# Swapped q and k of batches 1 to 3 by a lane shuffle instead of a projection, x of batch 1 loaded alone, regrouped zero products, and new orders on every engine

## The diff under test

`rope.b.1` is dropped from PE's list for batches 1 to 3. For these, VectorE's `rope.b.0` first shuffles the bank's lanes in pairs (i with i ^ 16 in each block of 32) into `rope_s`, then makes `rope_c`; a new GpSimd step `sin.b` multiplies `rope_s` by sin in place. Batch 0 keeps both projections. x of batch 1 has a load of its own ahead of the expert weights; x of batches 2 and 3 is loaded after the second piece of these weights instead of x of 1 to 3 after the first. The zero products go from 4 groups of 8 to 22 groups of 2 (32 to 44 products), ten of the groups between early steps of real work. All five orders are new; shown are their first lines and PE's last.

```diff
-WARM_PRODUCTS, WARM_COLS = 8, 256
+WARM_PRODUCTS, WARM_COLS = 2, 256
+SWAPPED_ON_PE = (0,)
+SWAP = [i ^ H for i in range(32)]
 PE_ORDER = """
-warm.0 warm.1 warm.2 warm.3 xnT.0 vg.0 rope.0.0 up.0 up.1 rope.0.1 gates_b.0.3 up.2 xnT.1 gates_b.0.0 vg.1 up.3
-rope.1.0 rope.1.1 gates_b.0.1 gates_b.0.4 up.4 up.5 xnT.2 gates_b.0.2 vg.2 up.6 up.7 rope.2.0 rope.2.1 up.8 up.9
-down.0 scan.0.0 scan.0.1 up.10 scan.0.2 up.11 scan.0.3 scan.0.4 down.1 down.2 scan.0.5 scan.0.6 down.3 scan.0.7
...
-down.36 down.37 down.38 wo.3 down.39
+warm.0 warm.1 warm.2 warm.3 warm.4 warm.5 warm.6 warm.7 warm.8 warm.9 warm.12 warm.10 xnT.0 warm.13 warm.11
+warm.14 warm.15 rope.0.0 rope.0.1 vg.0 warm.16 xnT.1 warm.17 up.0 up.1 vg.1 rope.1.0 gates_b.0.3 gates_b.0.0
+gates_b.0.1 up.2 warm.18 xnT.2 up.3 gates_b.0.4 warm.19 warm.20 gates_b.0.2 vg.2 up.4 up.5 rope.2.0 up.6 up.7
+warm.21 down.0 scan.0.0 scan.0.1 up.8 scan.0.2 down.1 scan.0.3 down.2 scan.0.4 scan.0.5 up.9 scan.0.6 scan.0.7
...
+down.32 wo.2 down.33 up.39 down.34 down.35 down.36 outT.3 down.37 down.38 down.39 wo.3
 DVE_ORDER = """
-norm.0.0 norm.0.1 gating.0.0 gating.0.1 split.0 gating.0.2 gating.0.3 norm.1.0 norm.1.1 gating.0.4 rope.0.0
-gating.0.5 gating.0.6 rope.0.1 hidden_u.0 parts.0.0 norm.2.0 parts.0.2 hidden_u.1 parts.0.4 norm.2.1 gating.1.0
+norm.0.0 norm.0.1 norm.1.0 norm.1.1 rope.0.0 rope.0.1 parts.0.0 gating.0.0 split.0 gating.0.1 gating.0.2
+parts.0.2 gating.0.3 norm.2.0 gating.0.4 gating.0.5 norm.2.1 gating.0.6 parts.0.4 norm.3.0 rope.1.0 hidden_u.0
 ACT_ORDER = """
-pad.0.1 moment.0 pad.0.0 xn.0 xnT.0 vg.0 round.0 gap_tanh.0 moment.1 tanh.0 round.1 xn.1 round.2 gates_b.0.3
+pad.0.1 moment.0 xn.0 xnT.0 pad.0.0 moment.1 round.0 vg.0 xn.1 parts.0.1 xnT.1 gap_tanh.0 parts.0.3 round.1
 POOL_ORDER = """
-pad.1.0 rstd.0 xnT_low.0 rstd.1 split.1 split.2 xnT_low.1 pad.1.1 rstd.2 split.3 split.4 parts.1.0 xnT_low.2
+pad.1.1 pad.1.0 rstd.0 xnT_low.0 rstd.1 xnT_low.1 rstd.2 split.1 sin.1 parts.1.0 split.2 parts.1.2 split.3
...
         def split_parts(eng, ops, b, i):
             if i == 0:
-                eng.wait_ge(v_free, after_v("rope", b, 2))
+                eng.wait_ge(v_free, after_v("rope", b, 2 if b in SWAPPED_ON_PE else 1))
+                if b not in SWAPPED_ON_PE:
+                    eng.wait_ge(sin_done, b)
...
                     if b == 0:
                         dve.wait_ge(consts_loaded, 16)
+                    if b not in SWAPPED_ON_PE:
+
+                        v.stream_shuffle(rope_s[:, :, :].rearrange("p m s -> p (m s)"), src.rearrange("p m s -> p (m s)"),
+                                         SWAP).then_inc(swap_done, 1)
                     term, by = ((rope_c, cos), (rope_s, sin))[swapped]
...
+                elif name == "sin":
+
+                    (b,) = index
+                    if b == 1:
+                        pool.wait_ge(consts_loaded, 16)
+                    pool.wait_ge(swap_done, b)
+                    g.tensor_tensor(rope_s[:, :, :], rope_s[:, :, :], sin.unsqueeze(1).to_broadcast([P, 2, S]), ALU.mult)\
+                        .then_inc(sin_done, 1)
...
+            dma(xin[:, 1:2, :, :], tokens(x[1:2])).then_inc(x_second_loaded, 16)
             for i in range(WGU_PIECES):
                 at = wgu_at + i * WGU_COLS
                 dma(const[:, at:at + WGU_COLS], consts[:, at:at + WGU_COLS]).then_inc(wgu_loaded[i], 16)
-                if i == 0:
-                    dma(xin[:, 1:B, :, :], tokens(x[1:B])).then_inc(x_rest_loaded, 16)
+                if i == 1:
+                    dma(xin[:, 2:B, :, :], tokens(x[2:B])).then_inc(x_rest_loaded, 16)
```

More of the change, by code:

```diff
@@ L105 @@
 PE_ORDER = """
-warm.0 warm.1 warm.2 warm.3 xnT.0 vg.0 rope.0.0 up.0 up.1 rope.0.1 gates_b.0.3 up.2 xnT.1 gates_b.0.0 vg.1 up.3
-rope.1.0 rope.1.1 gates_b.0.1 gates_b.0.4 up.4 up.5 xnT.2 gates_b.0.2 vg.2 up.6 up.7 rope.2.0 rope.2.1 up.8 up.9
-down.0 scan.0.0 scan.0.1 up.10 scan.0.2 up.11 scan.0.3 scan.0.4 down.1 down.2 scan.0.5 scan.0.6 down.3 scan.0.7
-down.4 scan.0.8 up.12 max.0.0 xnT.3 up.13 scan.0.9 down.5 scan.0.10 up.14 scan.0.11 down.6 scan.0.12 main.0.0
-main.0.1 scan.0.13 down.7 scan.0.14 main.0.2 main.0.3 scan.0.15 down.8 scan.1.0 main.0.4 main.0.5 down.9
@@ new lines @@
+warm.14 warm.15 rope.0.0 rope.0.1 vg.0 warm.16 xnT.1 warm.17 up.0 up.1 vg.1 rope.1.0 gates_b.0.3 gates_b.0.0
+gates_b.0.1 up.2 warm.18 xnT.2 up.3 gates_b.0.4 warm.19 warm.20 gates_b.0.2 vg.2 up.4 up.5 rope.2.0 up.6 up.7
+warm.21 down.0 scan.0.0 scan.0.1 up.8 scan.0.2 down.1 scan.0.3 down.2 scan.0.4 scan.0.5 up.9 scan.0.6 scan.0.7
+up.10 scan.0.8 down.3 scan.0.9 max.0.0 up.11 scan.0.10 down.4 scan.0.11 down.5 down.6 scan.0.12 xnT.3 up.12
+scan.0.13 up.13 scan.0.14 main.0.0 scan.0.15 down.7 main.0.1 rope.3.0 down.8 main.0.2 scan.1.0 main.0.3 up.14
@@ new lines @@
+main.0.4 scan.1.1 main.0.5 up.15 main.0.6 down.9 scan.1.2 main.0.7 max.0.1 up.16 scan.1.3 scan.1.4 pv.0.0
+scan.1.5 scan.1.6 down.10 main.0.8 main.0.9 scan.1.7 up.17 main.0.10 scan.1.8 max.1.0 down.11 main.0.11
+main.0.12 scan.1.9 up.18 scan.1.10 main.0.13 down.12 main.0.14 scan.1.11 scan.1.12 main.0.15 down.13 up.19
+scan.1.13 scan.1.14 pv.0.1 scan.1.15 main.1.0 main.1.1 up.20 scan.2.0 main.1.2 scan.2.1 down.14 main.1.3
+scan.2.2 main.1.4 max.1.1 up.21 main.1.5 scan.2.3 scan.2.4 main.1.6 up.22 down.15 scan.2.5 main.1.7 out.0
@@ new lines @@
+down.16 scan.2.6 up.23 scan.2.7 main.1.8 main.1.9 scan.2.8 pv.1.0 scan.2.9 max.2.0 main.1.10 main.1.11 up.24
+scan.2.10 vg.3 scan.2.11 up.25 main.1.12 scan.2.12 scan.2.13 down.17 main.1.13 outT.0 up.26 main.1.14 scan.2.14
+scan.2.15 main.1.15 up.27 scan.3.0 main.2.0 main.2.1 max.2.1 pv.1.1 scan.3.1 scan.3.2 main.2.2 up.28 main.2.3
+scan.3.3 scan.3.4 down.18 main.2.4 main.2.5 scan.3.5 down.19 main.2.6 up.29 scan.3.6 out.1 main.2.7 up.30
+scan.3.7 pv.2.0 scan.3.8 scan.3.9 main.2.8 up.31 main.2.9 scan.3.10 scan.3.11 main.2.10 up.32 down.20 max.3.0
@@ new lines @@
+wo.0 outT.1 down.21 scan.3.12 main.2.11 main.2.12 scan.3.13 down.22 main.2.13 down.23 scan.3.14 scan.3.15
+main.2.14 main.2.15 up.33 up.34 max.3.1 main.3.0 main.3.1 pv.2.1 main.3.2 main.3.3 down.24 down.25 main.3.4
+main.3.5 up.35 main.3.6 down.26 main.3.7 down.27 main.3.8 wo.1 main.3.9 pv.3.0 main.3.10 main.3.11 up.36
+main.3.12 out.2 main.3.13 down.28 main.3.14 down.29 main.3.15 up.37 up.38 pv.3.1 outT.2 down.30 out.3 down.31
+down.32 wo.2 down.33 up.39 down.34 down.35 down.36 outT.3 down.37 down.38 down.39 wo.3
@@ new lines @@
+round.2 moment.2 vg.1 tanh.0 gates_b.0.3 tanh.1 xn.2 gates_b.0.0 gates_b.0.1 tanh.2 round.3 parts.1.1 xnT.2
+gates_b.0.4 gap_tanh.1 tanh.3 parts.1.3 round.4 tanh.4 tanh.5 tanh.6 tanh.7 gates_b.0.2 moment.3 vg.2 tanh.8
+tanh.9 parts.2.1 tanh.10 xn.3 max.0.0 parts.2.3 tanh.11 send_shift.0.0.0 tanh.12 xnT.3 tanh.13 main.0.0 main.0.1
+main.0.2 main.0.3 tanh.14 main.0.4 main.0.5 tanh.15 main.0.6 max.0.1 main.0.7 send_shift.0.1.0 tanh.16 main.0.8
+main.0.9 main.0.10 max.1.0 tanh.17 main.0.11 main.0.12 send_shift.1.0.0 main.0.13 main.0.14 heads_t.0.0 tanh.18
@@ new lines @@
+main.0.15 parts.3.1 tanh.19 main.1.0 main.1.1 parts.3.3 main.1.2 tanh.20 main.1.3 max.1.1 main.1.4 heads_t.0.1
+tanh.21 send_shift.1.1.0 main.1.5 gap_tanh.2 main.1.6 tanh.22 main.1.7 tanh.23 main.1.8 main.1.9 max.2.0
+main.1.10 main.1.11 tanh.24 send_shift.2.0.0 vg.3 tanh.25 main.1.12 main.1.13 outT.0 tanh.26 heads_t.1.0
+main.1.14 main.1.15 main.2.0 max.2.1 tanh.27 main.2.1 main.2.2 heads_t.1.1 tanh.28 main.2.3 main.2.4 main.2.5
+send_shift.2.1.0 main.2.6 main.2.7 tanh.29 tanh.30 main.2.8 tanh.31 main.2.9 heads_t.2.0 main.2.10 tanh.32
@@ L144 @@
+max.3.0 send_shift.3.0.0 outT.1 gap_tanh.3 main.2.11 main.2.12 main.2.13 main.2.14 main.2.15 tanh.33 tanh.34
+main.3.0 max.3.1 send_shift.3.1.0 main.3.1 main.3.2 main.3.3 main.3.4 main.3.5 main.3.6 heads_t.2.1 main.3.7
+tanh.35 main.3.8 main.3.9 main.3.10 main.3.11 tanh.36 main.3.12 main.3.13 main.3.14 main.3.15 heads_t.3.0
+tanh.37 tanh.38 heads_t.3.1 outT.2 tanh.39 outT.3
 """
 DVE_ORDER = """
-norm.0.0 norm.0.1 gating.0.0 gating.0.1 split.0 gating.0.2 gating.0.3 norm.1.0 norm.1.1 gating.0.4 rope.0.0
@@ L163 @@
-hidden_u.33 wo.0 act.34 out.2 hidden_u.34 act.35 hidden_u.35 y.2 act.36 act.37 wo.1 hidden_u.36 act.38
-hidden_u.37 out.3 act.39 hidden_u.38 hidden_u.39 wo.2 wo.3 y.3
+norm.0.0 norm.0.1 norm.1.0 norm.1.1 rope.0.0 rope.0.1 parts.0.0 gating.0.0 split.0 gating.0.1 gating.0.2
+parts.0.2 gating.0.3 norm.2.0 gating.0.4 gating.0.5 norm.2.1 gating.0.6 parts.0.4 norm.3.0 rope.1.0 hidden_u.0
+gating.1.0 gating.1.1 hidden_u.1 gating.1.2 gating.1.3 hidden_u.2 norm.3.1 gating.1.4 hidden_u.3 gating.1.5
+hidden_u.4 gating.1.6 hidden_u.5 rope.2.0 hidden_u.6 hidden_u.7 scan.0.0 scan.0.1 scan.0.2 scan.0.3 hidden_u.8
@@ new lines @@
+scan.0.4 scan.0.5 scan.0.6 scan.0.7 hidden_u.9 scan.0.8 scan.0.9 gating.2.0 max.0.0 gating.2.1 act.10 scan.0.10
+hidden_u.10 act.11 scan.0.11 hidden_u.11 scan.0.12 scan.0.13 scan.0.14 scan.0.15 act.12 act.13 hidden_u.12
```

(29 more changed lines are left out.)

## The program it belongs to

```python
xn = layernorm(x)
q, k, v = xn @ wq.T, xn @ wk.T, xn @ wv.T            # 16 heads of 8
# rope on q and k, pairs (2i, 2i+1) of a head:
or_ = xr * cos - xi * sin
oi_ = xr * sin + xi * cos
attn = softmax(q @ k.T / sqrt(8)) @ v @ wo.T
y = sum over the top 2 of 16 experts of gate * (silu(g) * u) @ We_down.T
shared = (silu(xn @ Ws_gate.T) * (xn @ Ws_up.T)) @ Ws_down.T
out = x + attn + y + sigmoid(xn @ Wsg.T) * shared
```

## The kernel as it stood

| what | before |
|---|---|
| time, median of 3 runs | 126.88 us (126.86 to 127.02) |
| the profiled execution's own time | 126.69 us |
| its span, slowest core | 125.1 us (cores 123.5 to 125.1) |
| PE busy | 118.2 us, 95% |
| DVE busy | 94.7 us, 76% |
| ACT busy | 79.2 us, 63% |
| POOL busy | 56.3 us, 45% |
| PE's share of the chain of waits | 82% |

### One profiled run, no edit

How to read it: one execution, slowest core, us unless ns; L and a number is a source line. 1 busy time by engine, 2 the same in 40 slices (tenths; PEclk the granted TensorE clock), 3 DMA queues, 4 the chain that set the end, 5 groups by cost and what they waited for, 6 DMA issues and landing times.

```text
span 125.1 us, 3251 instructions; the slowest of 8 cores (123.5 to 125.1 us)
## 1 busy us (share of the span) xinstructions
PE 118.2 (95%) x1136; PEld 99.9 (80%) x1136; DVE 94.7 (76%) x259; ACT 79.2 (63%) x198; POOL 56.3 (45%) x73
## 2 busy tenths in 40 slices
PE   6956999999999999999999999999999999999990
PEld 4746879899879896889599779869599698797890
DVE  6248679689999999999989889997987736243252
ACT  7963699893258953478485647868476677587210
POOL 6220839999998910926940000008930000943140
PEclk9997799999999999999999999999999999999999
DMA  4899604086281198083023810970000098001011
GB/s 69 156 254 321 233 0 127 10 210 167 71 179 16 47 256 201 9 186 76 0 74 85 199 37 0 236 149 0 3 7 7 12 242 174 0 0 45 5 42 42
DMA packets 7676, 12.34 MB, mean 99 GB/s; under 512 B 1644, under 2 KB 5868, under 8 KB 6892
## 3 DMA queue, kind: packets, MB, share of 16 engines
q1 hardware_dynamic: 7404, 12.10, 39.0%
q10 hardware_dynamic: 256, 0.03, 0.2%
HBM read 9.91 MB, written 2.15 MB: 96 GB/s over the span
## 4 chain that ended last, share of the span: by engine, by line
PE 82%; DVE 8%; ACT 7%; issue 1%; DVEq 0%
PE gu_bank L433 22%; PE y_bank L585 12%; PE pv_bank L529 12%; PE a_bank L494 12%; PE v_bank L504 11%; PE v_bank L433 3%; ACT rows L646 3%; DVE neg_max L854 3%; PE a_bank L483 3%; PE a_bank L471 2%; PE v_bank L558 1%; PE v_bank L541 1%; DVE hidden L879 1%; DVE rope_s L840 1%; ACT L597 1%; PE a_bank L450 1%
## 5 line engine op out<-in xcount | busy, mean ns | idle before, releaser
L956 POOL TENSOR_TENSOR hidden<-hidden,gates_b 128x256 f32<-128x256 f32 x40 | 28.1, 731 | 43.1 <-DMA gates_b<-gates_dram 35.7
L697 ACT ACTIVATE probs<-a_bank 128x512 f32<-128x512 f32 x64 | 36.4, 595 | 13.7 <-PE a_bank L494 12.5
L854 DVE TENSOR_REDUCE neg_max<-v_bank 128x2 f32<-128x512 f32 x64 | 42.2, 685 | 3.0 <-PE v_bank L504 2.8
L433 PE MATMUL gu_bank<-xnT_high,weights_high 128*128 128x256 f32 x80 | 25.8, 323 | 1.2 <-DVE weights_low L406 1.0
L585 PE MATMUL y_bank<-const,hidden 128*128 128x128 f32 x160 | 23.3, 274 | 0.0
L433 PE MATMUL gu_bank<-xnT_low,weights_high 128*128 128x256 f32 x80 | 23.1, 289 | 0.0
L433 PE MATMUL gu_bank<-xnT_high,weights_low 128*128 128x256 f32 x80 | 23.0, 288 | 0.0
L504 PE MATMUL v_bank<-rows 123*128 123x256 bf16 x128 | 22.8, 274 | 0.1
L494 PE MATMUL a_bank<-rows 125*128 125x256 bf16 x128 | 22.2, 273 | 0.0
L585 PEld LDWEIGHTS y_bank<-const,hidden 128*128 128x128 f32 x160 | 20.5, 191 | 0.4
L433 PEld LDWEIGHTS gu_bank<-xnT_high,weights_high 128*128 128x128 f32 x80 | 15.6, 195 | 2.4 <-issue 2.1
(11 more groups left out here) (85 smaller groups left out, 157.0 us busy)
## 6 DMA issues: line engine op xcount, KB each, us to landing
gates_b<-gates_dram SPq DMA_DIRECT2D x6, 576.0 KB, 7.7
const<-consts SPq DMA_DIRECT2D x6, 256.0 KB, 7.9
parts_dram<-parts SPq DMA_DIRECT2D x4, 384.0 KB, 3.6
rows<-parts_dram SPq DMA_DIRECT2D x8, 192.0 KB
rows<-parts_dram SPq DMA_DIRECT2D x4, 256.0 KB
const<-consts SPq DMA_DIRECT2D x1, 704.0 KB, 8.5
rows<-parts_dram SPq DMA_DIRECT2D x4, 128.0 KB
out<-xin SPq DMA_DIRECT2D x4, 128.0 KB, 1.7
```

Of the source, the lines that this page charges most:

```text
L433: last = mm(dst, w[i], x_parts[j], start=(n == 0), stop=(n == len(PASSES) - 1))
L697: act_fn(probs[:, n % PB, :, :], src[:, :].rearrange("p (t s) -> p t s", t=T), ACT.Exp, scale=SCALE).then_inc(a_free, 1)
L854: v.tensor_reduce(neg_max[:, half, at, :], src[:, :].rearrange("p (t k) -> p t k", t=T), AX_X, ALU.max, negate=True).then_inc(v_free, 1)
L956: g.tensor_tensor(at, at, gates_b[b % DEPTH][:, min(ch, PAIRS), :], ALU.mult).then_inc(hidden_done, 1)
```

## Timing with the edit

New time over old: 0.9912, so faster.

| what | before | after |
|---|---|---|
| time, median | 126.95 us (126.86 to 127.26, 4 runs) | 125.87 us (125.76 to 126.04, 4 runs) |
| the profiled execution's own time | 126.69 us | 125.76 us |
| its span, slowest core | 125.1 us | 124.0 us |
| its other seven cores | 123.5 to 124.2 us | 123.6 to 123.8 us |
| PE / DVE / ACT / POOL busy | 118.2 / 94.7 / 79.2 / 56.3 us | 116.0 / 95.8 / 78.4 / 60.6 us |

The ratio is 0.9912, 95% interval 0.989 to 0.9933: 1.1 us faster. The profile's page is of the slowest core, and here that hides the main thing. These are the spans and mean granted clocks of cores, first of before, then of after.

A forecast was written before the change was run, and what follows sets the result against it. The prediction took TensorE to bound the kernel from about 35 to 122 us: 126.9 less 2.1 for dropped products, plus 0.4 to 1 at the start and in the fill, gives about 125.3 us, range 123.9 to 126.7.

The forecast's parts named there:

- A product that leaves the stream shortens the end by its own time: TensorE's gapless chain, about 35 to 122 us: three swapped-projection sets of six products gone save 2.1 us.
- has slack while batch 0 is scanned: GpSimd's path to the rows of batches 1 to 3: three added multiplies of about 1.3 us lengthen it harmlessly.
- 0.4 to 1 us at the start and in the fill: Cost added to the time for the kernel's start and fill: 0.4 to 1 us.
- The late start: First expert product, at 10.71 us before, starts an estimated 2 us later; net the start is 0.5 to 1 us worse.
- Some of the lower clock stays or moves: TensorE's early products at the lower clock: part of that loss remains or shifts; no size given.
- the 1.6 us on core 2: Before, 16 steps from 10.71 to 14.19 us take 0.22 us each, not 0.12: 1.6 us lost at the lower clock.
- Twelve zero products of 0.11 us fall largely into waits: TensorE's twelve added zero products, 0.11 us each, run mostly where it would wait anyway.
- The shuffle at 0.68 us: VectorE: the shuffle costs about what the multiply by sin did, 0.68 us, so VectorE pays nothing extra.
- GpSimd's multiply at 1.3 us: GpSimd: each of three added multiplies by sin takes about 1.3 us, a size like its add.
- the end at no gain: Kernel's end: the last product still has one add of 0.42 us behind it, so nothing is gained.

## Afterwards

### Why the prediction came out inside its range, with one term right and two wrong

**What the measured 1.1 us is.** Mainly the clock of the slowest core. In the two profiled executions the slowest core went from 125.1 us, with a mean granted clock of 0.986, to 124.0 us at 1.0, and the other seven from 123.5 to 124.2 us to 123.6 to 123.8 us: 0.9 us of the slowest core's 1.1 us is the way down to the next core, 124.2 us. Call a core whose mean granted clock was 0.995 or more one at full clock. In 21 of 23 runs of the kernel before, taken beside the experiments, at least one core was granted a mean clock below 0.99, and such cores ended at 125.7 us (median) where the full-clock cores ended at 124.1 us; the slowest core sets the time. The slowest core ended at 126.0 us (median) in those 23 runs, the slowest of the cores at full clock at 124.7 us. In four runs of the changed kernel no core of 32 fell below 0.995, and the slowest ended at 124.0 us; by these medians some 1.3 of 2.0 us is the clock, and the rest is that cores at full clock end earlier and closer together. With all of its zero products behind the first transpose taken out, the changed kernel lost the clock on 44 of 56 core spans (seven runs) and its whole gain: 128.06 us, ratio to before 1.0021 (0.9973 to 1.0069), though its full-clock cores still ended at 123.7 us. And regrouping the zeros of the old kernel alone gave 126.28 us, ratio 0.9927 (0.9894 to 0.996), with 5 of 72 core spans below 0.99 for 21 of 96. The Trainium skill, "TensorE: Matmul & The Clock Gate", Part 1, states that the throttled state is the default and activity releases it; the traces agree, with 0.21 us a product behind waits of 1.21 and 1.55 us, and 0.12 us where the second of these waits held eight zero products.

**"A product that leaves the stream shortens the end by its own time", 2.1 us for three projections.** Right in size inside the new orders: with the projections put back, full-clock cores took 125.5 us for 123.7 us, 1.8 us. Wrong as a property of the kernel: with the swap alone in the old orders such cores took 127.9 us for 124.1 us. There the step fails that GpSimd's longer path "has slack while batch 0 is scanned". It had none: ScalarE's rounding waited for GpSimd's add (3.04 us for 1.66 us before), the tanh of the experts stood behind it and came 2.56 us later, and on the core read the end came 4.0 us later. In the orders of the change the step holds but for the 0.3 us between 2.1 and 1.8. That the change works at all is owed to its orders, a condition that the prediction did not state.

**"0.4 to 1 us at the start and in the fill."** Too small. (The middle of that sum is 125.5 us; the 125.3 us that I gave takes 0.5 us for this term.) On cores at full clock, everything but the swap costs 1.4 us (125.5 us with the projections put back, 124.1 us before). The late start was seen in size: the first expert product begins at 13.00 us for 10.71 us on core 2. How the 1.4 us divides over the start, the zeros and the rest of the orders was not measured one by one. The swap's 1.8 us less this 1.4 us left a core at full clock 0.4 us faster, not the 1.6 us that I forecast for the time.

**"Some of the lower clock stays or moves."** Wrong, and worth the most: none of it stayed, and the sum had nothing for it. I had the 1.6 us on core 2 in front of me, did not ask for the other cores, and so took a loss of one core for a loss of all. The errors have opposite signs: 0.3 us too much for the products and 0.4 to 1 us for a start and fill that cost 1.4 us, against nothing for the clock. That the time came out inside the range, 0.57 us above my 125.3 us, is in part luck.

**"Twelve zero products of 0.11 us fall largely into waits."** Right. With the last eight of the 44 taken out the time stays at 125.95 us, ratio to before 0.9895 (0.9843 to 0.9948), and TensorE 0.78 us more idle in one stretch of 5 us.

**The shuffle at 0.68 us, GpSimd's multiply at 1.3 us and the end at no gain.** The shuffle took 0.73 us, the multiply 1.28 us, and one add of 0.42 us stands behind the last product before and after. All right within 0.05 us.

**What stays open.** Between the slowest core's span and the run's own time lay 1.55 us for the kernel before and 1.83 us for the changed one (medians), so some 0.3 us of the slowest core's gain does not reach the time. It goes with the new orders and loads: every kernel tried that had them showed 1.81 to 1.84 us, with the projections put back too, and every one with the old orders 1.54 to 1.63 us. Why is not known. Why regrouping the zeros in the old kernel also made the cores that still lost some clock end earlier (124.7 us for 125.7 us) was not followed up. In the profiled executions of the old kernel, with its own zeros and with regrouped ones, the one core that lost its clock was the one whose first zero products ended first (5.06 us for 5.83 to 6.51 us, and 4.22 us for 4.54 to 5.30 us); no run tests whether that is the cause.

### What to carry to other kernels

When the time is that of the slowest core, list span and granted clock of every core before pricing a change: a loss on one core in eight, in nearly every run, can be most of what there is to win, and a page of the slowest core alone shows it as if it were everybody's. In this kernel products of zeros paid in the waits of the first 13 us, where TensorE would otherwise stand still; the eight behind them neither helped nor cost, as something else was late there. Work moved to an engine with spare busy time is free only if no in-order engine has an urgent step standing behind a wait for it, so move the waiting step in the written order together with the work.

### What the runs showed of the hardware that was not expected

Some small VectorE operations on data in SBUF last until GpSimd's running operation ends. GpSimd and then VectorE of the changed kernel, core 2:

```profile
19.39 1.28 POOL L386 TENSOR_TENSOR qk<-rope_c,rope_s 128x512 f32<-128x512 f32 x1
20.64 1.09 POOL L413 TENSOR_TENSOR weights_low<-const,weights_high 128x512 fp32r<-128x512 f32 x1
```

```profile
19.53 1.17 DVE L781 CAST top_atf<-top_at 128x4 f32<-128x4 uint32 x1
20.74 1.07 DVE L784 TENSOR_TENSOR picked<-const,top_atf 128x64 f32<-128x64 f32 x1
21.73 0.41 DVE L890 TENSOR_TENSOR hidden<-act,gu_bank 128x256 f32<-128x256 f32 x1
```

The cast of four columns ends with GpSimd's add (20.70 and 20.67 us) and the comparison with its subtraction (21.81 and 21.73 us); over the four batches these two operations took 0.16 and 0.22 us at the median. The copy of four columns for the gates does the same (0.76 us for 0.17 us, ending at 23.92 us where GpSimd's subtraction ends at 23.89 us). The multiply of `hidden`, one of whose inputs is in PSUM, keeps its 0.41 us. Not every operation on SBUF alone is hit: beside a running GpSimd operation on the same core the search for the largest values (MAX8) took 0.25 us, FIND_INDEX8 0.17 us and BATCH_NORM_AGGREGATE 0.24 us, as elsewhere. The Trainium skill, "GPSIMD Engine Reference", section 1, Specifications, names contention of GpSimd with VectorE instructions in a two-port mode or with two SBUF inputs; the comparison, with two SBUF inputs, agrees with 1.07 us for 0.22 us.
